# Score maxima eight tiles ahead of the exponentials, and score banks rotated over four steps

**Profiler page.** The page is one execution under the profiler, slowest core; times in us unless marked ns, Lnnn a source line. Parts: engine busy times, 40 slices in busy tenths (PEclk is TensorE's granted clock), DMA queues, the critical chain, the costliest instruction groups (busy, mean ns, idle before and its releaser), DMA issues.

```text
span 825.0 us, 34858 instructions
## 1 busy us (share of the span) xinstructions
PE 806.2 (98%) x14912; PEld 468.1 (57%) x14912; DVE 734.8 (89%) x1012; ACT 613.7 (74%) x1356; POOL 366.0 (44%) x984
## 2 busy tenths in 40 slices
PE   7998999999999999999999999999999999999998
PEld 3534555555555555555555555555555555556655
DVE  7897999999999999999999999999999999676876
ACT  4546888888888888888888888888888888741221
POOL 6753445544444444444444444444444444435500
PEclk9999999999999999999999999999999999989999
DMA  5342014101010101010101010111011110000000
GB/s 188 57 142 58 20 45 97 44 20 44 21 44 21 44 21 44 21 44 20 37 28 38 27 34 29 35 30 35 31 30 35 29 36 3 3 1 14 13 5 22
DMA packets 25151, 31.15 MB, mean 38 GB/s; under 512 B 9626, under 2 KB 20780, under 8 KB 24148
## 3 DMA queue, kind: packets, MB, share of 16 engines
q1 hardware_dynamic: 23808, 28.18, 12.7%
q10 hardware_dynamic: 1188, 0.75, 0.3%
HBM read 23.14 MB, written 4.19 MB: 33 GB/s over the span
## 4 chain that ended last, share of the span: by engine, by line
PE 88%; DVE 5%; SPq 2%; ACT 1%; issue 1%; POOL 1%; DMA 1%; DVEq 0%; ACTq 0%; POOLq 0%
PE ps L1375 33%; PE ps L1325 31%; PE ps L1270 12%; PE ps L1421 3%; PE ps L1411 3%; PE ps L1412 3%; ACT probs L808 1%; PE ps L1215 1%; PE ps L1188 1%; DVE m_part L955 1%; SPq L327 1%; DVE stats L858 1%; PE ps L1222 1%; SPq L354 0%; PE ps L1341 0%
## 5 line engine op out<-in xcount | busy, mean ns | idle before, releaser
L955 DVE TENSOR_REDUCE m_part<-ps 128x1 f32<-128x1024 f32 x512 | 603.5, 1220 | 46.5 <-PE ps L1270 40.9
L808 ACT ACTIVATE probs<-ps 128x512 f32<-128x512 f32 x1024 | 529.1, 602 | 111.2 <-PE ps L1375 111.2
L1270 PE MATMUL ps<-moved,held 24*128 24x512 bf16 x3072 | 405.8, 378 | 1.1 <-DVE m_part L955 0.7
L1375 PE MATMUL ps<-moved,held 25*128 25x512 bf16 x3072 | 378.4, 377 | 3.7 <-DMA moved<-mTs 3.0
L1325 PE MATMUL ps<-probs,v_head 128*32 128x128 f32 x8192 | 279.2, 277 | 2.1 <-issue 0.3
L1325 PEld LDWEIGHTS ps<-probs,v_head 128*32 128x32 f32 x8192 | 210.1, 110 | 121.3 <-ACT probs L808 110.3
L1375 PEld LDWEIGHTS ps<-moved,held 25*128 25x128 bf16 x3072 | 149.7, 92 | 132.1 <-ACT probs L808 34.8
L572 POOL TENSOR_TENSOR acc<-acc,pv_part 128x128 f32<-128x128 f32 x192 | 87.4, 455 | 127.9 <-ACT pv_part L783 127.9
L579 POOL TENSOR_TENSOR rs<-ctxT,minus_one 128x4 f32<-128x4 f32 x64 | 65.2, 1018 | 156.7 <-DVE ctxT L972 156.7
L1270 PEld LDWEIGHTS ps<-moved,held 24*128 24x128 bf16 x3072 | 107.1, 92 | 38.0 <-DVE m_part L955 4.5
L546 POOL TENSOR_SCALAR m_max<-m_part 128x1 f32<-128x1 f32 x256 | 67.3, 263 | 61.2 <-DVE m_part L955 60.9
(11 more groups left out here) (141 smaller groups left out, 336.7 us busy)
## 6 DMA issues: line engine op xcount, KB each, us to landing
moved<-q_parts_scratch SPq DMA_DIRECT2D x30, 288.0 KB
moved<-k_parts_scratch SPq DMA_DIRECT2D x30, 144.0 KB
moved<-mTs SPq DMA_DIRECT2D x256, 1.5 KB
held<-q_parts_scratch SPq DMA_DIRECT2D x120, 24.0 KB
k_parts_scratch<-parts_k SPq DMA_DIRECT2D x1, 1536.0 KB, 5.3
q_parts_scratch<-parts_q SPq DMA_DIRECT2D x4, 384.0 KB, 5.5
held<-k_parts_scratch SPq DMA_DIRECT2D x30, 48.0 KB
x_sb<-_attn_hidden_states_dram SPq DMA_DIRECT2D x4, 256.0 KB, 4.7
```

Of the source, the lines that this page charges most:

```text
L808: nc.scalar.activation(probs[:, NB * k % PSLOTS + exp_slot(turn(k, last), half, lane), :], ps[:, exp_bank(turn(k, last), half, lane), :], ...
L955: nc.vector.tensor_reduce(m_part[:, mu // UNIT % 2, mu % UNIT, half:half + 1], ps[:, bank:bank + 2, :].rearrange("p a n -> p (a n)"), AX_X ...
L1270: ins = mm(ps[:, MB + 2 * half + lane - 2, :], held[row:row + BLOCK, b, mu % NT * P:(mu % NT + 1) * P], lanes_m(b)[row:row + BLOCK, g, hal ...
L1375: ins = mm(ps[:, exp_bank(turn(k, last), half, lane), :], held[row:row + ROWS_E, b, kt * P:(kt + 1) * P], lanes_e(b)[row:row + ROWS_E, j, ...
```

**Timings so far.**

| what | value |
|---|---|
| median of three runs | 826.16 us |
| the profiled execution: its own time, its span | 826.81 us, 825.0 us |
| PE, DVE, ACT, POOL busy | 806.2 (98%), 734.8 (89%), 613.7 (74%), 366.0 (44%) us |
| chain that ended last, by engine | PE 88%, DVE 5%, all others under 3% each |
| L955, DVE reduce of a half, 512 of them | 603.5 us, mean 1,220 ns |
| L808, ACT exp, 1,024 of them | 529.1 us, mean 602 ns |
| 200 to 600 us: weight load of L1325 (context) waited for ACT L808 | 67.8 us, 145 times |
| 200 to 600 us: weight load of L1375 (exp scores) waited for ACT L808 | 20.8 us, 105 times, longest 0.2 |
| 200 to 600 us: weight load of L1375 waited for "issue" | 11.1 us, 49 times, longest 0.2 |
| 200 to 600 us: L955 waited for PE L1270 (maxima) | 21.1 us, 86 times |
| granted TensorE clock of the run | 0.991 |

**Computes.**

```python
h = _layernorm(x) * (1 + ca) + sa
q, k, v = h @ Wq + bq, h @ Wk + bk, h @ Wv + bv      # split into 16 heads of 8
q = q * cos_pos + rotate_half(q) * sin_pos            # and k
scores = einsum('bhqd,bhkd->bhqk', q, k) / sqrt(8)
probs = softmax(scores)                                # over 2048 keys
ctx = einsum('bhqk,bhkd->bhqd', probs, v)
x = x + ga * ctx
...                                                    # layernorm, router, 8 experts with silu(gate) * up
```

**Change tried.** The prologue holds 8 tiles of maxima in place of 7. The four score banks of the exps are no longer swapped between two layouts by the step's parity: bank `(2 * half + lane + t) % 4`, with t the step, so that the layout turns over four steps, and the context bank is `k % 4`. Within a part, TensorE issues the exp matmul of lane 0, then both lanes of maxima, then that of lane 1, and each lane waits for its own bank. A half's maxima signal once, behind lane 3, where each of the two lanes had signalled. The transposition of the maxima moves from the second step of a unit of four to the first. In the last steps the waits of the fixed banks are by lane, and the experts' gate and up banks exchange places. The wait of `context` for the exps is not edited.

```diff
-PRO = 7
+PRO = 8
...
-LONE = PAIR - PRO
+LONE = PAIR - PRO + 1
...
 def turn(k, last):
-    return 0 if last and k > LONE else k % 2
+    return min(k, LONE + 1) if last else k
 def exp_bank(t, half, lane):
-    return 1 + 2 * half if lane else 2 * ((t + half) % 2)
-def exp_slot(t, half, lane):
-    return 3 * half if half == lane else 1 + (t + half) % 2
+    return (2 * half + lane + t) % NB
+def exp_slot(half, lane):
+    return 2 * half + lane
+def gate_bank(n):
+    return 2 * ((n + 1) % 2)
...
 def context_bank(k, last):
-    return SPARE if last and k > LONE else 2 * (k % 2)
+    return SPARE if last and k > LONE else k % NB
...
             def reduce_half(tile, mu, half):
-                dve.wait_ge(m_full, NB * tile + 2 * half + 2)
+                dve.wait_ge(m_full, 2 * tile + half + 1)
...
-                    if k % UNIT == 1 and after:
+                    if k % UNIT == 0 and after:
                         visits = NB * p + (ul + 1) // 2
                         transpose_max(unit + 1, ul + 1, None if first and ul == 0 else visits)
...
             def max_pass(mu, half, g):
                 for lane in (2, 3):
...
-                    if g == SPLITS - 1:
-                        ins.then_inc(m_full, 1)
+                if g == SPLITS - 1:
+                    ins.then_inc(m_full, 1)
...
-                    if first and k in (1, 5):
+                    if first and k in (0, 4):
                         pe.wait_ge(query0[2 + k // UNIT], 2 * 16)
...
+                    fixed = last and k > LONE + 1
                     for half in range(2):
-                        if not first or k > 0:
-                            early = 1 if last and k > LONE + 1 else 0
-                            pe.wait_ge(p_done, NB * step - 1 + half - (early if half == 0 else 0))
                         for part in range(SPLITS):
-                            for lane in (half, 1 - half):
-                                if (half == 1 and lane == 0 and part == 0 and (not first or k > 1)
-                                        and not (last and k > LONE + 1)):
-                                    pe.wait_ge(ev_done, step - 1)
+                            for lane in range(2):
+                                if lane == 1 and do_max:
+                                    if part == 0:
+                                        pair_free(PAIR * p + mu, half)
+                                    max_pass(mu, half, part)
+                                if part == 0 and fixed:
+                                    pe.wait_ge(p_done, NB * (step - 1) + 2 * half + lane + 1)
+                                elif part == 0 and half == 1 and lane == 1:
+                                    if not first or k > 1:
+                                        pe.wait_ge(ev_done, step - 1)
+                                elif part == 0 and (not first or k > 0):
+                                    pe.wait_ge(p_done, NB * (step - 1) + 2 * half + lane + 2)
                                 kt = key_tile(g, half, lane)
...
-                            if do_max:
-                                if part == 0:
-                                    pair_free(PAIR * p + mu, half)
-                                max_pass(mu, half, part)
```

More of the change, by code:

```diff
@@ L807, in pair @@
                         act.wait_ge(s_full[lane], 2 * step + half + 1)
-                        nc.scalar.activation(probs[:, NB * k % PSLOTS + exp_slot(turn(k, last), half, lane), :],
+                        nc.scalar.activation(probs[:, NB * k % PSLOTS + exp_slot(half, lane), :],
                                              ps[:, exp_bank(turn(k, last), half, lane), :], ACT.Exp,
@@ L826, in silu @@
                     act.wait_ge(h_ok, n - 1)
-                nc.scalar.activation(sg[:, n % 2, :], ps[:, 2 * (n % 2), :], ACT.Silu).then_inc(silu_done, 1)
+                nc.scalar.activation(sg[:, n % 2, :], ps[:, gate_bank(n), :], ACT.Silu).then_inc(silu_done, 1)
             def second_norm(n):
@@ L1120, in hidden @@
                     dve.wait_ge(down_mm, n - 1)
-                nc.vector.tensor_tensor(hh[:, n % 2, :], sg[:, n % 2, :], ps[:, 2 * (n % 2) + 1, :],
+                nc.vector.tensor_tensor(hh[:, n % 2, :], sg[:, n % 2, :], ps[:, gate_bank(n) + 1, :],
                                         ALU.mult).then_inc(h_ok, 1)
@@ L1321, in context @@
                     for lane in range(2):
-                        slot = probs[:, (NB * k + exp_slot(turn(k, last), half, lane)) % PSLOTS, :].rearrange(
+                        slot = probs[:, (NB * k + exp_slot(half, lane)) % PSLOTS, :].rearrange(
                             "p (b c q) -> p c b q", b=TPB, c=TPB)
@@ L1410, in gate_up @@
                     pe.wait_ge(h_ok, n - 1)
-                mm(ps[:, 2 * (n % 2), :], wg_sb[:, e, :], hT[:, col], start=True, stop=True)
-                mm(ps[:, 2 * (n % 2) + 1, :], wu_sb[:, e, :], hT[:, col], start=True, stop=True).then_inc(gu_mm, 1)
+                mm(ps[:, gate_bank(n), :], wg_sb[:, e, :], hT[:, col], start=True, stop=True)
+                mm(ps[:, gate_bank(n) + 1, :], wu_sb[:, e, :], hT[:, col], start=True, stop=True).then_inc(gu_mm, 1)
             def down(n):
```

**Estimate beforehand.** A 2.57 us step, set by a loop from TensorE's opening through ScalarE's first exp and the context, was taken to bound the kernel and stay unchanged. Sum: 826.2 + 2.4 (eighth tile) - 0.5 (last steps) = 828 us, range 822 to 831.

**Effect.** New time over old: 1.1185, so slower.

The changed kernel took 925.74 us (median of 4 runs, 921.17 to 933.72) where the kernel before took 827.02 (median of 4). The ratio is 1.1185, with a 95% interval of 1.1132 to 1.1239: 98.7 us slower, far outside the forecast range of 822 to 831.

A forecast was written before the change was run, and what follows sets the result against it.

The forecast's parts named there:

- the earlier transposition: VectorE's transposition of the maxima, moved earlier in the unit: said to lie beside the loop that sets the step, 0.
- The rival: 0.20 us gap at step opening shrinks, step falls towards VectorE's 2.45: about 798 us; faster by over 2% had 0.09.
- The loop of the step: Mid-kernel steps: opening to first exp 0.91, exp 0.60, 0.05 to context, 1.01 to next opening; 2.57 us stays.
- The floor of some 2.45 us: Rival's step length in mid-kernel: VectorE's two reductions of 2.36 us plus its transpositions.
- The eighth tile in the prologue: Prologue: delays the first exps by two reductions at 1.22 us, +2.4 us; the extra step without maxima gives nothing back.
- The return in the last steps: Last five steps: waits by lane may return about 0.5 us.

**Why the prediction was wrong.**

**The main cause.** The forecast was 828 us; the changed kernel took 925.74, where the kernel before took 827.02. The slowdown of 98.7 us comes from one edited line: VectorE's transposition of the maxima moved from the second step of each unit of four to the first, ahead of the moment at which GpSimd delivers its input. GpSimd splits the maxima only behind an addition that waits for ScalarE's copy of the first step's context part. VectorE, which works in order, stands 1.82 us a unit (116.8 us in all, 1.7 before), the full banks of maxima aren't emptied, and TensorE stops before its next maxima matmuls and all behind them. Four steps take 11.92 us where they took 10.35. With that line alone put back the changed kernel took 826.85 us; with that line alone put into the kernel before, 927.96 (a second run, at a lower granted clock, 946.31), though there the last maxima needed are also reduced too late for it; with the line as changed, but GpSimd splitting before it adds, 827.33.

**The step that failed: the earlier transposition was put at nothing.** The prediction said that the single signal, the lane order and the earlier transposition "lie beside this loop: 0", the loop being the one through TensorE and ScalarE that sets the length of a step, and it gave no reason. For the reductions the move is covered: the maxima too are computed one tile earlier. But the transposition reads GpSimd's output, and GpSimd's program wasn't edited: its split stays tied to ScalarE's copy in the unit's first step. The trace of the kernel before told it: split done at 405.70, transposition at 406.46, so 0.76 us to spare, and the move takes away a step of 2.57; 1.81 us are missing, and the measured wait is 1.82. GpSimd was 44% busy, and VectorE's transposition waited for it for 1.7 us in the whole run. That 1.7 meant that the wait was met in time, not that it had time to spare.

**The rival was on the wrong side.** The strongest way to another result was given as 798 us, faster, by a shorter gap at the step's opening; slower by over 2% had a chance of 0.03. The prediction named what the change might free, and nothing that a moved instruction might have to wait for.

**The loop of the step: right.** The forecast said that the step is set by opening, first exp, context (0.91 + 0.60 + 0.05 + 1.01 = 2.57 us), which the change keeps, so that freeing the opening matmul from the third exp gives nothing. With the transposition put back, and the freed opening left in, a step took 2.58 us (402.04 to 404.62), the gap before its opening was still 0.20, and the kernel's ratio to before was 0.9981 (0.9957 to 1.0005). The floor of some 2.45 us that VectorE would set wasn't reached.

**The eighth tile in the prologue: nearly right.** It was forecast to delay the first exps by 2.4 us. With the transposition put back, the first exp came 20.31 us after the first reduction (55.87 against 35.56), before 17.74 (52.80 against 35.06): 2.57.

**The return in the last steps: wrong place.** The waits by lane were forecast to give back some 0.5 us there. This and the next figures are from one profiled execution of each kernel. From the last exps to the end the kernel with the transposition put back had 98.6 us (825.2 less 726.6), before 98.3 (825.0 less 726.7): none. But from the first exp to the last it had 670.7 us against 673.9, 3.2 less, which pays for the tile. The traces show where: four steps took 10.35 us before (first exps at 88.79 and 99.14), the first of a unit 2.62 instead of 2.57, and 10.30 with the transposition put back (86.52 to 96.82), without the longer one; 0.05 in 63 units is 3 us. Which edit removes it wasn't tried.

**What to carry to other kernels.**

Before an instruction is moved earlier in an in-order engine, follow its input back to the engine that makes it, and further to what that engine waits for in its own program order; the room is the time between the producer's end and the consumer's start in the trace before, here 0.76 us, and not the idle time shown, which is near zero both for ample room and for none. When all work for a later stage is shifted by one step, every engine that hands it on must shift too: here the early transposition cost 98.7 us with GpSimd's order as it was, and with its order turned the kernel was back at the old time (827.33 us), no faster. An engine that is idle most of the time (GpSimd, 39% busy) can set the end when its one late result holds up an engine that has buffers to empty.

**What the runs showed of the hardware.**

In the profiled run of the changed kernel, the kernel with the gaps, the granted clock of TensorE fell in places amid the kernel, where the kernel before had 1.00. The stretches of 4 us around one fall (length; busy time and count of PE, PEld, DVE, ACT and POOL; the granted clock; share of DMA time, GB/s):

```profile
96.00:100.00 4.00, 2.79 (x58) 1.15 (x52) 3.37 (x4) 2.54 (x7) 0.68 (x4) 0.99 0.03 6
100.00:104.00 4.00, 4.00 (x60) 2.02 (x63) 2.27 (x4) 1.84 (x5) 2.16 (x5) 0.59 0.00 0
104.00:108.00 4.00, 3.99 (x100) 2.41 (x100) 3.78 (x4) 3.65 (x9) 0.70 (x2) 1.00 0.02 4
```

TensorE was busy for 2.79 of 4 us, and in the next stretch the mean granted clock was 0.59, so most of it was spent at the lower of the two levels, 1.2 GHz, and not at 2.4: a maxima matmul took 524 ns there on average, and 378 in the stretch behind it, at 1.00. From 80 to 120 us the mean was 0.87, from 200 to 600 us 1.00, with the same waits in both, so that the gaps alone don't fix when it falls. The clock goes with the spread of the changed kernel's runs and isn't the slowdown: the run with a mean clock of 0.976 took 933.72 us, the one with 0.993 still 921.17, and the kernel before had 0.991 at 826.81.
